# The front of a fused transformer layer: norm in two halves, other load order, some vector work on other engines

## The edit

x's tiles 0 to 7 get their norm first, alone; the second half's statistics follow as a separate item, and two plan items give the rest of its norm (two Newton steps, then the third and the biases) to GpSimd. The bias vectors are masked on GpSimd instead of VectorE, from a copy that ScalarE takes out of PSUM. The loads are issued in another order: x's chunks 0 and 1, then Wq and Wk, then the first half of the rotary tables, then the rest. `f_all`'s first heads are loaded after the stacks of both halves of group 0, and `b_all` and `f_all` of the other heads (issued by ScalarE) after the first half's stacks have landed. The token weights are issued by GpSimd at the end of the front. Chunk 3 is normalised by VectorE instead of ScalarE. The warm-up matmuls go from 24 and 10 to 16 and 8.

```diff
-WARM_FIRST, WARM_PROJ, WARM_SLOTS = 24, 10, 8
+WARM_FIRST, WARM_PROJ, WARM_SLOTS = 16, 8, 8
...
-PROLOGUE = [("LN",), ("XN", 0), ("XN", 1), ("XT", 0), ("VEC",), ("ZERO",), ("XN", 2),
-            ("PROJ", 0, 0), ("XT", 1), ("HI", 0, 0), ("REST", 0, 0), ("PROJ", 0, 1), ("LOAD",), ("MID", 0, 0),
-            ("HI", 0, 1), ("XN", 3), ("REST", 0, 1), ("LO", 0, 0), ("XT", 2), ("MID", 0, 1), ("LO", 0, 1),
-            ("PROJ", 1, 0), ("HI", 1, 0), ("REST", 1, 0), ("PROJ", 1, 1), ("XT", 3), ("MID", 1, 0), ("HI", 1, 1),
-            ("REST", 1, 1), ("LO", 1, 0), ("PROJ", 2, 0), ("MID", 1, 1), ("LO", 1, 1), ("ADD", 2, 0), ("PROJ", 2, 1),
-            ("PROJ", 3, 0), ("PROJ", 3, 1), ("ADD", 2, 1), ("ADD", 3, 0), ("ADD", 3, 1)]
+PROLOGUE = [("LN", 0), ("XN", 0), ("XT", 0), ("XN", 1), ("VEC",), ("LN", 1), ("PROJ", 0, 0), ("XT", 1),
+            ("HI", 0, 0), ("REST", 0, 0), ("PROJ", 0, 1), ("LN", 2), ("MID", 0, 0), ("HI", 0, 1), ("XN", 2),
+            ("PROJ", 1, 0), ("REST", 0, 1), ("LO", 0, 0), ("PROJ", 1, 1), ("MID", 0, 1), ("XT", 2),
+            ("HI", 1, 0), ("LO", 0, 1), ("ZERO",), ("XN", 3), ("REST", 1, 0), ("HI", 1, 1), ("PROJ", 2, 0),
+            ("XT", 3), ("MID", 1, 0), ("REST", 1, 1), ("PROJ", 2, 1), ("LO", 1, 0), ("MID", 1, 1), ("LO", 1, 1),
+            ("ADD", 2, 0), ("PROJ", 3, 0), ("PROJ", 3, 1), ("ADD", 2, 1), ("ADD", 3, 0), ("ADD", 3, 1), ("LOAD",)]
...
+        r_raw = probs[0:H, 1, 0, 0:NV]
...
         @block.sync
         def _(sp):
-            for c in range(NCH):
+            def load_x(c):
                 sp.dma_start(x_sb[:, c * CH:(c + 1) * CH, :], x_tiles[:, c * CH:(c + 1) * CH, :]).then_inc(x_in[c], 16)
-            for i, w in enumerate((Wq, Wk, Wv, Wp)):
-                sp.dma_start(w_attn[:, i, :], w[:, :]).then_inc(w_in, 16)
-            sp.dma_start(wide[:, 0:2 * T], c_wide[:, 0:2 * T]).then_inc(rope_in, 16)
+
+            def load_turns(h):
+
+                half = [w[:, 0:2 * T].rearrange("p (s h c) -> p s h c", s=2, h=2)[:, :, h, :] for w in (wide, c_wide)]
+                sp.dma_start(half[0], half[1]).then_inc(rope_in[h], 16)
+
+            load_x(0)
+            load_x(1)
+            sp.dma_start(w_attn[:, 0, :], Wq[:, :]).then_inc(wqk_in, 16)
+            sp.dma_start(w_attn[:, 1, :], Wk[:, :]).then_inc(wqk_in, 16)
+            load_turns(0)
+            load_x(2)
+            load_x(3)
+            load_turns(1)
+            for i, w in enumerate((Wv, Wp)):
+                sp.dma_start(w_attn[:, 2 + i, :], w[:, :]).then_inc(w_in, 16)
...
             load_tiles(sp, b_all, r_vec, 0, HG, toep_in)
-            load_tiles(sp, f_all, g_vec, 0, HG, factors_in)
...
                 load_q(0, 0, (c,), half_in[c])
                 sp.wait_ge(first_out[1], 16 * (c + 1))
                 load_k(0, 0, (c,), half_in[c])
+            load_tiles(sp, f_all, g_vec, 0, HG, factors_in)
             for c in range(2):
                 store_parts(c, (1,), next_out)
             put_max(0, 0)
...
             pool.memset(v_all[:, :, :, :, D:D + 1], 1.0).then_inc(fixed, 1)
-            pool.wait_ge(w_in, 64)
-            pool.dma_start(router[:, :], Wr[:, :]).then_inc(late_in, 16)
-            pool.dma_start(fn_col[:, :], f_norm.rearrange("(p a) -> p a", a=1)).then_inc(late_in, 16)
...
+            def load_token_weights():
+                pool.dma_start(router[:, :], Wr[:, :]).then_inc(late_in, 16)
...
+            def vectors():
+                pool.wait_ge(vec_exp, 2)
+                pool.wait_ge(mask_in, 16)
+                pool.tensor_tensor(r_sb, r_raw, vmask[:, 1, :], ALU.add).then_inc(vec_done, 1)
+                pool.tensor_tensor(g_sb, g_sb, vmask[:, 0, :], ALU.mult).then_inc(vec_done, 1)
+
+            def late_roots(steps):
+
+                r = slice(TPB, TT)
+                v, t, dst = newton[:, 0, r], newton[:, 1, r], rstd[:, 0, r]
+                if steps == 2:
+                    pool.wait_ge(late_guess, 1)
+                for _ in range(steps):
+                    after(pool.tensor_tensor(t, dst, dst, ALU.mult))
+                    after(pool.tensor_tensor(t, t, v, ALU.mult))
+                    after(pool.tensor_scalar(t, t, -0.5, 1.5, ALU.mult, ALU.add))
+                    after(pool.tensor_tensor(dst, dst, t, ALU.mult))
+                if steps == 2:
+                    return
+                after(pool.tensor_tensor(xn_bias[:, r], mv[:, r, 0], dst, ALU.mult))
+                after(pool.tensor_scalar(xn_bias[:, r], xn_bias[:, r], -1.0, None, ALU.mult))
+                pool.sem_inc(late_bias, 1)
...
+                if kind == "LN":
+                    if what[1]:
+                        late_roots(3 - what[1])
+                elif kind == "VEC":
+                    vectors()
+                elif kind == "LOAD":
+                    load_token_weights()
...
         def _(act):
-            act.dma_start(wide[:, 2 * T:], c_wide[:, 2 * T:]).then_inc(c_in, 16)
             act.dma_start(onehot, c_onehot[:, :]).then_inc(t_in, 16)
             act.dma_start(tab[:, :], table[:, :]).then_inc(t_in, 16)
+            act.dma_start(wide[:, 2 * T:], c_wide[:, 2 * T:]).then_inc(c_in, 16)
             act.dma_start(bcol[:, 0:1], bq.rearrange("(p a) -> p a", a=1)).then_inc(c_in, 16)
             act.dma_start(bcol[:, 1:2], bk.rearrange("(p a) -> p a", a=1)).then_inc(c_in, 16)
-            act.dma_start(vmask, c_mask[:, :, :]).then_inc(t_in, 16)
-            act.dma_start(bv_row[:, :], bass.AP(tensor=bv.tensor, offset=0, ap=[[0, P], [1, C]])).then_inc(rope_in, 16)
-
-            act.wait_ge(w_in, 64)
+            act.dma_start(vmask, c_mask[:, :, :]).then_inc(mask_in, 16)
+            act.dma_start(bv_row[:, :], bass.AP(tensor=bv.tensor, offset=0, ap=[[0, P], [1, C]])).then_inc(bv_in, 16)
+
+            act.wait_ge(wqk_in, 32)
...
             def normalise(c):
                 for t in range(c * CH, (c + 1) * CH):
-                    act.wait_ge(bias_done, 1)
+                    if c < 2:
+                        act.wait_ge(bias_done, 1)
+                    else:
+                        act.wait_ge(late_bias, 1)
                     act.activation(xn[c][:, t % CH, :], x_sb[:, t, :], ACT.Identity, bias=xn_bias[:, t:t + 1],
                                    scale=rstd[:, 0, t:t + 1]).then_inc(xn_done[c], 1)
 
             act.wait_ge(vec_ps, 2)
             act.activation(g_sb, ps_slot[0:H, 1, 0:NV], ACT.Exp, scale=SCALE).then_inc(vec_exp, 1)
+            act.activation(r_raw, ps_slot[0:H, 1, 512:512 + NV], ACT.Copy).then_inc(vec_exp, 1)
...
                 if kind == "XN":
-                    if what[1]:
+                    if what[1] in (1, 2):
                         normalise(what[1])
...
                 elif kind == "LOAD":
 
                     act.wait_ge(vec_out, 32)
+                    act.wait_ge(half_in[0], HALF_IN)
                     load_tiles(act, b_all, r_vec, HG, H - HG, toep_rest)
                     load_tiles(act, f_all, g_vec, HG, H - HG, factors_rest)
...
-            pe.wait_ge(t_in, 48)
+            pe.wait_ge(t_in, 32)
...
                 if k == 1:
 
-                    pe.wait_ge(vec_done, 2)
+                    pe.wait_ge(vec_exp, 2)
...
                 pe.wait_ge(slot_used, k - 1)
+                if c == 0:
+                    pe.wait_ge(w_in, 32)
...
-            def first_norm():
-                for t in range(TT):
+            def first_norm(h):
+
+                tiles = range(h * TPB, (h + 1) * TPB)
+                for t in tiles:
                     if t % CH == 0:
                         dve.wait_ge(x_in[t // CH], 16)
                     dve.bn_stats(stats[:, t, :], x_sb[:, t, :]).then_inc(st_done, 1)
-                stat_count[0] += TT
-                dve.wait_ge(st_done, TT)
-                for t in range(TT):
+                stat_count[0] += TPB
+                dve.wait_ge(st_done, stat_count[0])
+                for t in tiles:
                     dve.bn_aggr(mv[:, t, :], stats[:, t, :]).then_inc(mv_done, 1)
-                dve.wait_ge(mv_done, TT)
-                after(dve.tensor_scalar(newton[:, 0, :], mv[:, :, 1], LN_EPS, None, ALU.add))
-                rsqrt(rstd[:, 0, :], newton[:, 0, :], newton[:, 1, :])
-                dve.scalar_tensor_tensor(out=xn_bias[:, :], in0=mv[:, :, 0], scalar=-1.0, in1=rstd[:, 0, :], op0=ALU.mult,
-                                         op1=ALU.mult).then_inc(bias_done, 1)
-
-            def normalise_first():
-                for t in range(CH):
-                    dve.tensor_scalar(xn[0][:, t, :], x_sb[:, t, :], mv[:, t, 0:1], rstd[:, 0, t:t + 1],
-                                      ALU.subtract, ALU.mult).then_inc(xn_done[0], 1)
-
-            def vectors():
-                dve.wait_ge(vec_exp, 1)
-                dve.wait_ge(t_in, 48)
-                dve.tensor_tensor(g_sb, g_sb, vmask[:, 0, :], ALU.mult).then_inc(vec_done, 1)
-                dve.tensor_tensor(r_sb, ps_slot[0:H, 1, 512:512 + NV], vmask[:, 1, :], ALU.add).then_inc(vec_done, 1)
```

(55 more changed lines are left out.)

## The program it belongs to

```python
def layernorm(x, eps=1e-05):
    return (x - x.mean(-1)) / sqrt(x.var(-1) + eps)
xn = layernorm(x)
q, k, v = heads(xn @ Wq + bq), heads(xn @ Wk + bk), heads(xn @ Wv + bv)
q = q * cos + rotate_half(q) * sin
k = k * cos + rotate_half(k) * sin
bias = rel_bias_table[bucket(rel_pos)]
att = (einsum("bhid,bhjd->bhij", q, k) + bias) / sqrt(D)
att = softmax(where(causal, att, -inf))
y = einsum("bhij,bhjd->bhid", att, v) @ Wp + bp
x = x + y
x = x + moe(layernorm(x), ...)
```

## The kernel as it stood

| what | before |
|---|---|
| time, median of 3 runs | 451.73 us (449.97 to 453.53) |
| time of the profiled execution | 447.07 us |
| its span, first to last instruction | 445.6 us |
| mean granted TensorE clock | 0.949 |
| busy: PE, DVE, ACT, POOL | 382.5, 309.3, 224.0, 268.4 us |
| granted clock in 0 to 37 us, 37 to 50 us | 1.00, 0.87 |
| DMA share in 15 to 20, 20 to 25, 25 to 30, 37 to 50 us | 0.31, 0.77, 1.12, 0.42 |

### Profiler output for the unedited kernel

How to read it: one execution, slowest core, us unless ns; L and a number is a source line. 1 busy time by engine, 2 the same in 40 slices (tenths; PEclk the granted TensorE clock), 3 DMA queues, 4 the chain that set the end, 5 groups by cost and what they waited for, 6 DMA issues and landing times.

```text
span 445.6 us, 7356 instructions
## 1 busy us (share of the span) xinstructions
PE 382.5 (86%) x2470; PEld 176.8 (40%) x2470; DVE 309.3 (69%) x722; ACT 224.0 (50%) x498; POOL 268.4 (60%) x242
## 2 busy tenths in 40 slices
PE   8985879999999999999989989998878587999800
PEld 2432434444434334444435333432225224666500
DVE  4786787766777877777876898884465648566514
ACT  1650344767667766666667756657851120333200
POOL 7474084578569779559578357869821560166650
PEclk9998998999999999999999999999995888999965
DMA  8595665103704207915005100003700102133118
GB/s 227 100 288 144 120 138 98 15 1 80 175 1 80 33 0 151 298 47 108 4 1 94 17 2 3 14 14 100 239 19 8 43 30 70 40 96 96 47 47 278
DMA packets 30459, 37.45 MB, mean 84 GB/s; under 512 B 4757, under 2 KB 25045, under 8 KB 30101
## 3 DMA queue, kind: packets, MB, share of 16 engines
q1 hardware_dynamic: 24378, 29.91, 27.6%
q0 software_dynamic: 2240, 4.21, 3.1%
q10 hardware_dynamic: 3808, 2.92, 2.3%
HBM read 28.56 MB, written 12.75 MB: 93 GB/s over the span
## 4 chain that ended last, share of the span: by engine, by line
PE 62%; DVE 18%; DMA 5%; POOL 5%; issue 4%; ACT 4%; SPq 1%; DVEq 0%; POOLq 0%; ACTq 0%
PE ps_av L1128 14%; PE ps_slot L1020 12%; PE ps_st L1099 12%; DVE neg_max L1346 7%; PE ps_slot L1024 5%; PE ps_st L1203 3%; PE ps_slot L1213 3%; ACT probs L910 2%; PE ps_slot L1159 2%; POOL probs L732 2%; PE ps_st L1205 2%; PE ps_st L1107 2%; DMA x_sb<-in_L_attn_x_dram 2%; PE ps_av L1205 1%; POOL parts L800 1%
## 5 line engine op out<-in xcount | busy, mean ns | idle before, releaser
L910 ACT ACTIVATE probs<-ps_st 128x512 f32<-128x512 f32 (+3 forms) x384 | 168.6, 494 | 103.0 <-PE ps_st L1099 100.9
L1346 DVE TENSOR_REDUCE neg_max<-ps_slot 128x1 f32<-128x640 f32 (+7 forms) x184 | 175.8, 989 | 55.6 <-PE ps_slot L1024 53.5
L732 POOL TENSOR_TENSOR probs<-probs,f_all 128x960 f32<-128x960 f32 (+2 forms) x65 | 123.7, 1904 | 10.4 <-ACT probs L910 5.5
L1020 PE MATMUL ps_slot<-k_stack,q_stack 128*128 128x512 bf16 (+3 forms) x384 | 100.7, 332 | 10.9 <-DVE neg_max L1346 6.1
L1099 PE MATMUL ps_st<-q_stack,k_stack 128*128 128x512 bf16 (+3 forms) x384 | 103.3, 329 | 2.8 <-ACT probs L910 2.4
L1128 PE MATMUL ps_av<-probs,v_all 128*9 128x512 f32 (+3 forms) x768 | 80.8, 494 | 2.1 <-POOL probs L732 1.8
L729 POOL TENSOR_SCALAR_AFFINE_SELECT probs<-probs 128x512 f32<-128x512 f32 x58 | 37.1, 639 | 68.5 <-ACT probs L910 68.3
L1024 PE MATMUL ps_slot<-b_all,flip_b 128*128 128x240 bf16 (+2 forms) x288 | 66.3, 255 | 0.0
L1099 PEld LDWEIGHTS ps_st<-q_stack,k_stack 128*128 128x128 bf16 x384 | 34.5, 97 | 73.9 <-ACT probs L910 54.0
L1020 PEld LDWEIGHTS ps_slot<-k_stack,q_stack 128*128 128x128 bf16 x384 | 36.0, 99 | 44.2 <-DVE neg_max L1346 12.6
L737 POOL DMA_INDIRECT slots<-token_rows,slot_no x32 | 33.3, 1040 | 30.1 <-DVEq L1534 22.1
(11 more groups left out here) (188 smaller groups left out, 400.2 us busy)
## 6 DMA issues: line engine op xcount, KB each, us to landing
q_stack<-q_parts SPq DMA_DIRECT2D x21, 192.0 KB
slots<-in_c_rows_dram SPq DMA_DIRECT2D x4, 528.0 KB, 9.3
probs<-slots SPq DMA_DIRECT2D x8, 264.0 KB, 2.6
parts<-in_c_rows_dram SPq DMA_DIRECT2D x4, 512.0 KB, 9.6
q_stack<-parts SPq DMA_DIRECT2D x4, 512.0 KB, 5.5
k_stack<-k_parts SPq DMA_DIRECT2D x14, 128.0 KB
f_all<-g_vec ACTq DMA_DIRECT2D x1, 1536.0 KB, 11.5
q_parts<-part_all SPq DMA_DIRECT2D x16, 96.0 KB, 3.3
```

The lines of the kernel that those rows point to most:

```text
L732: pool.tensor_tensor(pr, pr, f_of[:, n % (H // HG), :, fo:fo + hi - lo], ALU.mult).then_inc(near_done, 1)
L910: act.activation(probs[:, u % PBUF, g, c0:512], ps_st[:, ST_NO[what] % 3, c0:512], ACT.Exp, scale=SCALE).then_inc(exp_done, 1)
L1020: pe.matmul(ps_slot[:, slot, o + lo:o + hi], q_stack[:, buf, t // MT, g, t % MT * P:(t % MT + 1) * P], k_stack[:, buf, lo // CW, g, 0:hi - ...
L1346: dve.tensor_reduce(neg_max[:, t // MT, heads[0]:heads[-1] + 1, t % MT], src, AX.X, ALU.max, negate=True).then_inc(slot_used, 1)
```

## Expected

One serial chain, from x landing through norm, projection, store and return to the first row maximum at 37.78 us, sets the time; that maximum 3.7 us earlier, less 0.6 for the loads, gains 3.1: 448.6 us, between 445.0 and 451.8.

## On the chip

Slower: a run takes 1.5% more time than it did.

| what | before | after |
|---|---|---|
| time, median of 10 runs each | 449.89 us (446.85 to 453.53) | 456.78 us (454.49 to 458.56) |
| ratio | 1 | 1.0151, interval 1.0111 to 1.0190 |
| the profiled execution, time and span | 447.07, 445.6 us | 457.43, 455.7 us |
| mean granted TensorE clock | 0.949 | 0.928 |

The kernel became 1.5% slower, 6.9 us by the medians. The two profiled executions lie 10.1 us apart in span, as that of before lies 2.8 us under its median. What follows is about the first 60 us, at whose end 8.1 us of these have arisen; sizes are then taken from timed kernels. Ratios leave out executions whose clock was low throughout (four of the 19 of the kernel before in one later series), so a ratio need not be the quotient of the two medians given.

A forecast was written before the change was run, and what follows sets the result against it.

The forecast's parts named there:

- forecast near 34 us: First row maximum on VectorE: after rotations ending 2.5 us earlier and 1.18 us of normalising, about 3.7 us earlier than 37.78.
- charged 0.6 us for falling on later transfers: Toeplitz loads at their later place, on the second half's stacks, the factors and the stored maxima: 0.6 us taken off.
- the second half has slack: Behind the first row maximum: all later work follows that point, so an earlier start moves the end about as far.
- The slow outcome that the forecast named: Postponed factors take 11.5 us beside the second stacks, TensorE stands some 7 us; 0.08 for slower by over 1%.
- A faster return of the first stacks: Store and return of the first parts: with the Toeplitz loads moved behind the stacks, about 2 us given back.
- not 4.5: The first stacks' data on their return: 4.5 us earlier, with 2.5 us from the norm and about 2 from store and return.
- GpSimd's small operations and VectorE's statistics fit in gaps: In the norm at the start: GpSimd's added small operations and VectorE's second-half statistics should fit in gaps.
- the 2.5 forecast: Norm of x in halves: the first chunk's normalisation begins near 11.5 us instead of 13.96, 2.5 us gained.
- 1.18 us of normalising for chunk 3: VectorE before its first row maximum: normalising chunk 3 there takes 1.18 us of the 2.5 us by which its rotations end earlier.

## Review

### Why the prediction was wrong

The forecast was 448.6 us, a gain of 3.1 us; the kernel takes 456.78, a loss of 6.9. The main cause of the loss is the new place of the Toeplitz loads, which bring the bias and factor tiles: with only these put back where they were the time falls from 456.78 to 451.79 us, and with only these postponed in the old kernel it rises from 449.94 to 455.44.

The miss of 10.0 us has two parts. By the profiled executions 5.8 us are there at the first row maximum, which was forecast near 34 us and came at 39.79; putting the loads back leaves it at 39.98. The other 4 us come behind it, where the loads now run. The first three points below are on the loads, the last four on the front.

- **The loads were charged 0.6 us for falling on later transfers. This step failed, and it made most of the loss: the measured net charge is 5.0 us.** The loads' 2816 KB (2304 KB by ScalarE, 512 KB by SyncE) moved from a stretch where one store on the path paid for them into one where three things in a row need a quick transfer: the store of the second half of the q and k parts, its return as stacks, and the row maxima. In the changed kernel the DMA share was 1.13 in 44 to 50 us, where it was 0.26 before; the 96 KB stores of k parts took 8.7 us in the median instead of 2.3, and 4 KB of maxima 7.0 instead of 1.8. The second half's own store took 5.20 us and its return 7.80, and TensorE stood 4.29 us for `k_stack`. The Trainium skill, in "DMA: Bandwidth & Descriptors", section "Issuing engines are not separate DMA queues", says that transfers issued by different engines run on the same 16 DMA engines and interleave; the trace agrees, since the slowed stores were issued by SyncE and the large loads mostly by ScalarE.
- **That the second half has slack was an unspoken step of the same error.** The forecast followed the first half of the stacks to the first maximum and took all later work to shift with it. In the old kernel the second half had slack only because VectorE's maxima filled the time until 45.03 us; its transfers were short as the loads were over by then. Moving the loads behind the second half as well did not help (455.22 us): the maxima's 4 KB then took 5.4 us. By the medians this traffic cost 5.0 us at the first of the two later places that were tried and 3.4 us at the second.
- **The slow outcome that the forecast named, an end at 455.5 us, came close in time by luck, for its wait did not occur.** It had the postponed factors take 11.5 us, the time of the largest load, and TensorE stand before them. That load is the other heads' 1536 KB; the factors that TensorE turns first are the 512 KB by SyncE, which took 5.3 us in the kernel before. In the changed kernel they, issued at 43.45, landed 9.7 us later, at 53.15, before TensorE came to them at 56.83. The wait was for `k_stack`.
- **A faster return of the first stacks: right, and more than forecast.** The store of the first parts was to give back 2 us; it went from 4.90 us to at most 1.92, 3 us. The lines of the changed kernel are the store, the load that waits for it, and ScalarE's first Toeplitz load, which waits for the whole first half:

```profile
28.06 0.32 SPq L546 DMA_DIRECT2D q_parts<-part_all  x1
...
29.98 1.21 SPq L583 DMA_DIRECT2D q_stack<-q_parts  x3
```

```profile
35.60 0.39 ACTq L508 DMA_DIRECT2D b_all<-r_vec  x1
```

  But the store began at 28.06 instead of 26.75, so the first half was in by 35.60 us instead of 37.08, 1.5 us earlier and not 4.5. Most of that delay is GpSimd's: its second part of the root steps kept it until 25.04 us, while the rounding that its next subtraction needs was done at 24.20.
- **That GpSimd's small operations and VectorE's statistics fit in gaps failed.** x did come early: the statistics of its first half were done at 6.18 us. Then four of VectorE's small operations for the root, 0.17 us each when alone, took 4.10 us together, since each ran until a GpSimd instruction ended. The timeline of the changed kernel, VectorE and GpSimd:

```profile
6.88 1.75 DVE L1340 TENSOR_SCALAR newton<-mv 128x8 f32<-128x8 f32 x1
8.66 0.58 DVE L1312 TENSOR_SCALAR rstd<-newton 128x8 uint32<-128x8 uint32 x1
...
10.88 0.85 DVE L1317 SCALAR_TENSOR_TENSOR newton<-newton 128x8 f32<-128x8 f32 x1
11.77 0.92 DVE L1318 SCALAR_TENSOR_TENSOR rstd<-newton,rstd 128x8 f32<-128x8 f32 x1
```

```profile
5.09 3.51 POOL L697 MEMSET k_stack<- 64x4096 f32 x1
8.66 0.56 POOL L699 MEMSET v_all<- 128x256 f32 x1
10.70 1.01 POOL L770 TENSOR_TENSOR y_raw<-probs,y_all 16x384 bf16<-16x384 f32 x1 [1.48 <-ACT probs L893]
11.67 0.98 POOL L771 TENSOR_TENSOR y_raw<-y_raw,y_all 16x384 f32<-16x384 f32 x1
```

  The ends meet pair by pair: 8.63 and 8.60 us, 9.24 and 9.22, 11.73 and 11.71, 12.69 and 12.65. So 3.4 us of the earlier x were lost, 2.0 of them to memsets that were there before and 1.4 to the masking that the change gave to GpSimd, and chunk 0 was normalised from 12.80 instead of 13.96, 1.2 us gained of the 2.5 forecast. The Trainium skill, in "SBUF — State Buffer", section "Who interferes with whom", describes a port pair that VectorE and GpSimd share as a lock: whoever holds it keeps it for a whole instruction and the other stops. These rows agree. Before, VectorE ran its statistics beside the same memset, at 0.22 us each as later, and its root steps after it. That this cost end time is not shown; no kernel without it was run.
- **"1.18 us of normalising for chunk 3" was 3.07 us.** Four operations on VectorE took 1.11 us together for chunk 0 and 3.07 us for chunk 3, where GpSimd's subtractions ran beside them:

```profile
12.80 1.11 DVE L1353 TENSOR_SCALAR probs<-x_sb,mv,rstd 128x128 f32<-128x128 f32 x4
...
29.08 3.07 DVE L1353 TENSOR_SCALAR probs<-x_sb,mv,rstd 128x128 f32<-128x128 f32 x4
```

```profile
29.55 2.26 POOL L721 TENSOR_TENSOR token_rows<-token_rows,part_all 128x512 f32<-128x512 f32 x2
```

  Two of the four took 1.2 us each and began within 0.05 us of a subtraction of 1.15 us, as in the rows above. VectorE's turns by position and ScalarE's next rounding then came later. With the loads early and this one task back on ScalarE (1.64 us there) the first maximum fell from 39.98 to 37.36 us and the time from 451.79 to 449.33 us. That is 2.5 us across two series of runs, and 2.0 within one, against a kernel with the task on VectorE and a longer warm-up (451.37). It is the second cause, and as large as what the change still lost with the loads early (1.9 us).
- **What remains.** With the loads early and chunk 3 on ScalarE, the other parts (norm in halves, bias vectors on GpSimd, x ahead of the weights) come to a ratio of 0.9978 (0.9933 to 1.0024), with 1 inside its interval: no gain that the runs can tell. The first maximum at 37.36 us against 37.78 says the same. The forecast had no term for TensorE's clock, but the projections of chunk 0 ran partly at half clock in three of five profiled kernels with the new front (0.66 to 0.67 in 15 to 20 us; in the changed kernel 2.08 and 1.56 us where 1.12 and 1.02 were taken before). With ScalarE's loads moved behind the second stacks the clock was 1.00 there, though the program up to that point is the same, and the first store began at 26.60 us instead of 28.06 and the first maximum at 38.33 instead of 39.79: 1.5 us of the 5.8 in that profile. What lowered the clock stays open. With the loads early, the longer warm-up gave 451.37 us and the shorter one 451.79, so no gain from it is seen.

### What to carry to other kernels

Before a bulk load is moved off the path, list what small transfers fall into its new place and how long each may take: a load that nobody waits for can still lengthen the stores and returns beside it, here from 2.3 to 8.7 us in the median. Follow the path past the first point that the change frees; here, with the loads postponed alone, the first maximum came 1.26 us earlier, and TensorE then waited 4.61 us for the next round trip. Before work is given to VectorE or GpSimd as "idle", look at what the other of the two runs at that moment, since short operations can last until the long instruction beside them ends, as 0.17 us became 1.75 us beside a memset here.

### What the runs showed of the hardware that was not expected

- A transfer of 4 KB took 1.8 us on quiet DMA engines and 5.4 to 8.7 us beside the Toeplitz loads, where the 96 KB stores took 7.6 to 9.7 us in the median in the same three kernels; so its small size did not spare it the wait. The largest load itself took 11.5 us before and 16.5 to 20.5 us in its new places.
- Four normalisations of 128x128 on VectorE took 1.11 us alone and 3.07 us beside GpSimd, more than ScalarE's 1.64 us, so the faster engine by its own rows was the slower one in place.
- With the same warm-up of 16 and 8 matmuls the granted clock in 15 to 20 us was 0.67 in the changed kernel, 0.66 with the loads put back and 1.00 with ScalarE's loads behind the second stacks, kernels that do not differ before 17 us. So one profile of such a stretch says little about a change that is meant to hold the clock.
